# Weighing and adding the gathered expert rows on ScalarE and GpSimd instead of VectorE

### What does this kernel compute?

```python
x = L0_attn_x                                    # (16, 256, 128)
x = x + 0.5 * _L0_ffn_ref(_layernorm(x), ...)    # 8 experts, the best 2 of each row, GELU
x = x + _L0_attn_ref(_layernorm(x), ...)         # RoPE, causal softmax
x = x + 0.5 * _L0_ffn_ref(_layernorm(x), ...)
# inside the expert block, with G, I = top_k(sigmoid(x @ Wg), 2):
# out[n] = sum over k of G[n, k] * y[I[n, k]][n]
```

### What was edited?

VectorE's `combine` is gone. ScalarE multiplies the four gathered blocks by their gates in place (`weighted`, at n = 0 of the turn), and GpSimd adds them to x in two operations over both row blocks (`combine`, after its gathers and before the other work of the turn). VectorE's `statistics` waits for GpSimd's sum. ScalarE's `rows_out` moves from n = 0 to n = 2, and `high_rows` from n = 2 to n = 4.

```diff
--- before.py
+++ after.py
@@ -228,7 +228,7 @@
 
         at = {n: sem(f"at_{n}") for n in (
             "xa", "xaT", "xaTc", "qkv", "vtmp", "vext", "rot", "hi", "lo", "qkT", "qkTc", "S", "max",
-            "qmT", "qmTc", "ST", "exp", "PV", "Oc", "OT", "att", "attT", "attTc", "wo", "xadd", "yg0", "yg1", "stats", "dev")}
+            "qmT", "qmTc", "ST", "exp", "PV", "Oc", "OT", "ygs", "comb", "att", "attT", "attTc", "wo", "xadd", "yg0", "yg1", "stats", "dev")}
         s_xc = [sem(f"s_xc{c}") for c in range(NC)]
         s_const = sem("s_const")
         s_half = [sem(f"s_half{n}") for n in range(2)]
@@ -524,6 +524,13 @@
                     deviation_pow(pool, st, stats2[:, 1 - par, :, :], [ln_s[:, k, :] for k in range(4)],
                                   mean_s[:, 1 - par, :], rstd_s[:, 1 - par, :], shift_s[:, 1 - par, :], 4).then_inc(at["dev"], 1)
 
+                def combine(b, par):
+                    xt = x[:, 2 * b:2 * b + 2, :]
+                    pool.wait_ge(at["ygs"], b + 1)
+                    st.did(pool.tensor_tensor(xt, xt, yg[:, par, :, 0, :], ALU.add))
+                    st.wait()
+                    pool.tensor_tensor(xt, xt, yg[:, par, :, 1, :], ALU.add).then_inc(at["comb"], 1)
+
                 def low_rows(i):
                     ts = slice(2 * i, 2 * i + 2)
                     pool.wait_ge(rt["high"], i + 1)
@@ -553,6 +560,8 @@
                             deviate(b, par)
 
                     rows()
+                    if has(3):
+                        combine(b + 3, 1 - par)
                     if has(-2):
                         low_rows(b - 2)
                     for m, i in enumerate(sent_in(b)):
@@ -1000,6 +1009,15 @@
                     act.activation(xnT[:, 0, 0:2, :, :].rearrange("p a b c -> p (a b c)"), row_bank(i)[:, :].bitcast(F16)[:, 0:4 * P],
                                    ACT.Copy).then_inc(rt["Tc"], 1)
 
+                def weighted(b, par):
+
+                    act.wait_ge((at["yg0"], at["yg1"])[par], 64 * (b // 2 + 1))
+                    for t in range(2):
+                        for kk in range(TOPK):
+                            ins = act.activation(yg[:, par, t, kk, :], yg[:, par, t, kk, :], ACT.Copy,
+                                                 scale=gate[:, kk, 2 * b + t:2 * b + t + 1])
+                    ins.then_inc(at["ygs"], 1)
+
                 def merged_back(b):
                     act.wait_ge(at["attT"], b)
                     wait(act, "wo", b - 1)
@@ -1019,9 +1037,11 @@
                             act.activation(xaT[:, :], bank[5][:, 0:L], ACT.Copy).then_inc(at["xaTc"], 1)
                         if back and n == 3:
                             merged_back(b)
-                        if has(-2) and n == 0:
+                        if has(3) and n == 0:
+                            weighted(b + 3, 1 - par)
+                        if has(-2) and n == 2:
                             rows_out(b - 2)
-                        if has(-2) and n == 2:
+                        if has(-2) and n == 4:
                             high_rows(b - 2)
                         if has(-2) and n == 9:
                             rows_back(b - 2)
@@ -1190,20 +1210,11 @@
                 def row(t):
                     return x[:, bass.ds(t, 1), :].rearrange("p a d -> p (a d)")
 
-                def combine(b, par, n):
-
-                    dve.wait_ge((at["yg0"], at["yg1"])[par], 64 * (n + 1))
-                    for kk in range(TOPK):
-                        for t in range(2):
-                            tt = 2 * b + t
-                            ins = dve.scalar_tensor_tensor(out=row(tt), in0=yg[:, par, t, kk, :], scalar=gate[:, kk, bass.ds(tt, 1)],
-                                                           in1=row(tt), op0=ALU.mult, op1=ALU.add)
-                        st.did(ins)
-                        st.wait()
-
                 def statistics(b, par, has):
 
                     wait(dve, "dev", b + 2)
+                    if has(3):
+                        dve.wait_ge(at["comb"], b + 4)
                     if has(-1):
                         dve.wait_ge(at["xadd"], b)
                     for n, k in ((0, 3), (2, -1)):
@@ -1408,8 +1419,6 @@
                             rope(b + 2, n // 2 - 2)
                         if front and n in (8, 9):
                             low(b + 2, par, n - 8)
-                        if has(3) and n == 3:
-                            combine(b + 3, 1 - par, pair(3))
                         if has(-2) and n == 11:
                             evacuate(b - 2)
                         if n in todo:
```

### Where does the old version spend its time?

The page is one execution under the profiler, slowest core; times in us unless marked ns, Lnnn a source line. Parts: engine busy times, 40 slices in busy tenths (PEclk is TensorE's granted clock), DMA queues, the critical chain, the costliest instruction groups (busy, mean ns, idle before and its releaser), DMA issues.

```text
span 799.9 us, 20206 instructions
## 1 busy us (share of the span) xinstructions
PE 591.1 (74%) x6573; PEld 406.0 (51%) x6606; DVE 608.0 (76%) x1514; ACT 376.7 (47%) x823; POOL 458.1 (57%) x623
## 2 busy tenths in 40 slices
PE   0411299999952799999898989899881399999920
PEld 0401278888851345444454545454431288888810
DVE  6999558878843768788888888888636289999925
ACT  1540044445421156766666666666541144455523
POOL 6463677777607523444465656444576058888844
PEclk9999999999995589999999999999855599999975
DMA  8070023333511000000011111100111223223136
GB/s 251 1 210 0 18 64 82 84 81 87 78 37 38 16 12 15 21 22 22 22 37 32 37 32 38 31 22 22 34 51 59 82 68 87 82 84 84 60 130 212
DMA packets 54323, 48.89 MB, mean 61 GB/s; under 512 B 7536, under 2 KB 45456, under 8 KB 54224
## 3 DMA queue, kind: packets, MB, share of 16 engines
q1 hardware_dynamic: 45136, 28.93, 12.6%
q0 software_dynamic: 9088, 18.66, 9.0%
HBM read 25.77 MB, written 19.70 MB: 57 GB/s over the span
## 4 chain that ended last, share of the span: by engine, by line
PE 51%; DVE 28%; issue 7%; ACT 4%; DMA 3%; POOL 3%; SPq 1%; DVEq 0%; POOLq 0%; ACTq 0%
PE bank L940 6%; DVE q_s L1187 5%; PE bank L939 5%; PE bank L925 5%; PE bank L927 5%; PE bank L926 5%; PE bank L941 4%; DVE slab L1528 3%; PE bank L914 2%; PE bank L672 2%; PE bank L696 2%; PE bank L796 2%; DVE rot L1378 2%; DVE stage L1374 2%; DVE stats L1212 2%
## 5 line engine op out<-in xcount | busy, mean ns | idle before, releaser
L1107 ACT ACTIVATE hid<-bank,b_c 128x256 f32<-128x256 f32 x312 | 122.2, 474 | 194.3 <-PE bank L927 194.3
L1187 DVE TENSOR_REDUCE q_s<-bank 128x2 f16<-128x512 f32 (+1 forms) x192 | 131.5, 693 | 35.2 <-PE bank L678 19.1
L1015 ACT ACTIVATE hid<-bank 128x512 f32<-128x512 f32 x192 | 113.7, 593 | 56.4 <-PE bank L669 30.6
L939 PE MATMUL bank<-w_hl,hid_hl 128*128 x624 | 123.8, 224 | 8.6 <-DVE ys L1595 7.5
L600 POOL DMA_INDIRECT y_table<-ys,slab x78 | 100.4, 1287 | 48.6 <-DVE slab L1569 24.6
L940 PE MATMUL bank<-w_hl,hid_hl 128*128 x624 | 121.6, 224 | 0.3
L941 PE MATMUL bank<-w_hl,hid_hl 128*128 x624 | 120.4, 222 | 0.0
L593 POOL DMA_INDIRECT xs<-xn_table,idx x78 | 95.1, 1220 | 30.4 <-issue 16.5
L1588 DVE TENSOR_TENSOR hid_hl<-hid,hid_hl 128x1024 f16<-128x1024 f32 x78 | 95.6, 1225 | 2.7
L925 PE MATMUL bank<-xT,w_hl 128*128 128x256 f16 x312 | 88.6, 284 | 5.0 <-DVE xT L1579 5.0
L926 PE MATMUL bank<-xT,w_hl 128*128 128x256 f16 x312 | 88.6, 284 | 0.0
(11 more groups left out here) (274 smaller groups left out, 1380.6 us busy)
## 6 DMA issues: line engine op xcount, KB each, us to landing
xs<-region SPq DMA_DIRECT2D x39, 129.0 KB, 2.2
y_table<-ys SPq DMA_DIRECT2D x39, 128.0 KB
w_hl<-y_table SPq DMA_DIRECT2D x16, 256.0 KB, 5.3
x<-in_L_attn_x SPq DMA_DIRECT2D x4, 512.0 KB, 6.4
stage<-in_L_ffn_W SPq DMA_DIRECT2D x2, 1024.0 KB, 7.0
xn_table<-slab SPq DMA_DIRECT2D x4, 512.0 KB, 5.9
slab<-slab SPq DMA_DIRECT2D x16, 128.0 KB
out<-x SPq DMA_DIRECT2D x8, 256.0 KB, 3.7
```

Of the source, the lines that this page charges most:

```text
L939: pe.matmul(dst, hh[0], w[0], start=(ft == 0), stop=False)
L1015: act.activation(pr[:, j % 2, part, :], bank[2 + n % 2][:, :], ACT.Exp, scale=SC).then_inc(at["exp"], 1)
L1107: ins = act.activation(hid[:, u, ft, :], bank[2 * u + ft // 2][:, (ft % 2) * TILE:(ft % 2 + 1) * TILE], ACT.Gelu_apprx_tanh, bias=b1_c[:, ...
L1187: dve.tensor_reduce(dst, bank[n % 2][:, :].rearrange("p (g k) -> p g k", g=ng), AX.X, ALU.max, negate=True).then_inc(at["max"], 1)
```

### How fast was the old version?

| what | value |
|---|---|
| median of 3 runs | 799.87 us (798.86 to 802.72) |
| the profiled execution | 801.62 us, its span 799.9 us |
| TensorE (PE) matmul busy | 591.1 us, 74% |
| VectorE (DVE) busy | 608.0 us, 76% |
| ScalarE (ACT) busy | 376.7 us, 47% |
| GpSimd (POOL) busy | 458.1 us, 57% |
| 400 to 560 us (steady turns): PE / DVE / ACT / POOL busy | 143.84 / 139.41 / 107.78 / 86.81 of 160.00 us |
| granted TensorE clock there | 1.00 |

### Did it help?

Run time went up by 0.83%.

The changed kernel took 807.04 us (median; 799.07 to 809.65), the kernel before 799.87 us: a ratio of 1.0083, with an interval of 1.0044 to 1.0122. It is slower by about 6.6 us. Executions of one kernel scatter by 10 us and more, so the costs are read from the traces, stretch by stretch, and times in attention are counted from its first gather (238.13 us before, 235.96 us after). Outside attention the two profiled executions differ too, by 2.17 us less ahead of it and 1.17 us more behind it, where the change edits nothing.

The account below looks back on a forecast made before the run. It took GpSimd to bound the start, and TensorE, waiting for ScalarE's exponential, the steady turns. 3.0 (start) + 2.8 (11 turns) + 2.0 (two turns before) - 1.2 (last three) = +6.6 us: 805.5 us, range 797 to 812.

Parts of the forecast that it names:

- The start: Start of attention, before anything overlaps: GpSimd's adds ahead of the statistics lengthen the path, +3.0 us in all.
- In the first turn: Start of attention: two adds with their wait, VectorE's row statistics of 0.48 us and two hand-overs, +2.1 us.
- the two adds: GpSimd's adds of 128x256 at the start: 0.65 us each, 1.4 us for two with their wait.
- In the second: Next turn of the start, where GpSimd already waited for VectorE: about +0.9 us.
- the 1.0 us that GpSimd waited anyway: Second of the two starting turns: GpSimd already waited 1.0 us for VectorE, so less is lost there.
- VectorE's relief: Steady turns: VectorE gives up 1.27 to 1.61 us of weighing, of which only 0.25 us a turn comes back.
- ScalarE's delay: Steady turns: weighings replace the normalisation, exponential 0.5 us later; net +0.25 in each of 11 turns, +2.8 us.
- The two first turns with scores, 0 and 1: Two turns before the steady ones, with no normalisation yet: +1.0 us each, +2.0 us.
- The last three turns: End of attention: these turns only lose the normalisation ahead of the exponential, -0.4 us each, -1.2 us.
- The rival: Turns: VectorE, not TensorE, sets the pace; 0.6 us or more a turn gained, about 793 us; faster 0.22.

### Why was the prediction right in its total, and where its steps missed?

The forecast was 805.5 us (+0.7%), the measurement 807.04 us (+0.83%, interval 0.44 to 1.22%). The main cause is that both new places of the work lie on the path to the end, while the old one, VectorE in the steady turns, had little of it. Two costs are shown. GpSimd's adds at the start of attention, where nothing overlaps, delay the second normalised x by 3.62 us; with VectorE weighing and adding in those two turns only, this delay is gone and the kernel takes 0.9969 (0.9930 to 1.0008) of the time before. (In the profiled executions 2.89 us of the difference to the changed kernel are a shorter turn 0, the first with scores, by TensorE's clock. With these two turns alone as in the change, the delay is 3.61 us in the trace and the ratio 1.0050, with an interval from 0.9999, so the whole time bears this cost out only weakly.) And ScalarE's weighings delay an exponential in every steady turn; put alone into the kernel before, with the normalisation moved on as in the change, they lengthen the twelve turns that run at the full clock by 2.02 us of 236.73, against 2.15 us for the whole change.

**The start was forecast at +3.0 us; it is +3.62.** In the first turn the sum nearly held: 2.1 us forecast, 2.15 measured, with 1.54 us and not 1.4 for the two adds. In the second, 0.9 was forecast and 1.47 measured. The forecast's own terms, 2.1 less the 1.0 us that GpSimd waited anyway, make 1.1; the rest is the two adds, estimated from a longer one at 1.4 us together, which took from 256.38 to 258.15, 1.77 us. The first of them took 0.97 us where such an add otherwise takes 0.73; it ran beside VectorE's add of the rotary embedding. (The small operations behind the adds are eleven, not ten; the sum does not use their number.)

**That VectorE's relief gives back 0.25 us a turn on top of ScalarE's delay was wrong.** Alone, the relief is worth about that on average: with the weighing and adding left out and nothing moved, twelve turns took 2.67 us less, 0.22 each, though nothing in turns 1, 2, 3 and 5 and about 0.5 in turns 7, 8, 9 and 11. But the two do not add. With ScalarE's part alone in the kernel before, the twelve turns take 238.75 us while VectorE still has its work; in the changed kernel, where it has been relieved as well, 238.88. GpSimd's adds do not hide a gain there: in 300 to 542 us neither VectorE nor TensorE waits for GpSimd. What shows is the chain that ended last. In the kernel before, the weighing and adding held 4.4% of it between 330 and 537 us; with ScalarE's part alone, the same work holds none of it, and VectorE's share falls from 47.8% to 23.8% while TensorE's rises from 32.0% to 47.3%. So behind the late exponential the path runs through TensorE, and time freed on VectorE turns into waiting for scores: 16.7 us in 330 to 560 us in the changed kernel, where VectorE waited 1.9 before. The two paths had been close all along: the 4.4% are 9.1 us, and leaving the work out was still worth only 2.67, since the chain then runs through TensorE's projection (7.9% of it instead of 1.4%).

**ScalarE's delay had the right mechanism and the wrong size.** The weighings were to bring the exponential of step 1 0.5 us later; four of them take 1.27 us and the normalisation in whose place they stand 0.87, which makes 0.4, and by that much TensorE's wait grew, from 0.33 to 0.73 us, in each of turns 2 to 12. Less the 0.25 for VectorE's relief, 0.25 a turn was forecast as the net loss, 2.8 us over these turns. They took 1.62 us more: turns 2 to 6 each 0.26 to 0.41 us, the later even ones 0.16 to 0.30, while turns 7, 9 and 11 got shorter by 0.54, 0.16 and 0.16. They got shorter with ScalarE's part alone too (0.55, 0.16, 0.17), so VectorE's relief is not needed for it, though with its work left out they are shorter as well (0.57, 0.56, 0.50); with only the start changed, turn 7 alone got shorter, by 0.37. What shortens them was not isolated.

**The two first turns with scores, 0 and 1, which have no normalisation yet, were forecast at +1.0 us each.** Turn 1 took 0.53 us more. The 1.0 is about all of the 1.27 us of weighing, less the 0.25 for VectorE's relief; but the exponential had time to spare, and TensorE's idle time ahead of the job that needs it grew only from 0.21 to 0.73 us. Turn 0 took 0.82 us more, but it varies from 18.70 to 23.24 us with the return of TensorE's clock, so nothing can be read from it.

**The last three turns were forecast to give back 1.2 us; they gave 0.21.** Turns 13 and 14 got 0.12 us shorter each: of the 0.87 us of normalisation taken away from in front of the exponential, only 0.12 had reached TensorE, whose idle time fell from 0.33 to 0.21. So in turns 1, 13 and 14 the turn lost or gained the change of TensorE's wait, not the length of the job ahead of the exponential. Timelines of TensorE's weight loads, for turns 1 and 13; before:

```profile
305.11 0.10 PEld L653 LDWEIGHTS bank<-mask_kq,ident_b 128*128 128x128 bf16 x1 [0.21 <-issue]
...
540.54 0.10 PEld L653 LDWEIGHTS bank<-mask_kq,ident_b 128*128 128x128 bf16 x1 [0.33 <-ACT hid L1015]
```

After:

```profile
307.95 0.10 PEld L662 LDWEIGHTS bank<-mask_kq,ident_b 128*128 128x128 bf16 x1 [0.73 <-ACT hid L1033]
...
544.88 0.10 PEld L662 LDWEIGHTS bank<-mask_kq,ident_b 128*128 128x128 bf16 x1 [0.21 <-issue]
```

That the forecast sum of 6.6 us and the 6.42 us by which attention ended later in the traces agree is luck, since these misses cancel: too little at the start (3.0 for 3.62), too much in turns 0 and 1 (2.0 for 1.35) and in turns 2 to 12 (2.8 for 1.62), and too much given back at the end (1.2 for 0.21). In a second profiled execution of the changed kernel attention ended 3.96 us later than before and not 6.42, because of TensorE's clock in turn 0 and in the last three turns.

**The rival, that VectorE paces the turns and the change gains 0.6 us or more in each, falls.** With VectorE's whole weighing and adding left out, twelve turns took 2.67 us less and not 7 us or more.

**Moving the normalisation on was needed.** With it put back between the weighings and the exponential, TensorE waits 1.50 us a turn for the exponential, and the turns at the full clock take another 0.71 to 0.77 us each; with two turns in which the clock fell, the twelve take another 11.28 us.

The Trainium skill, in "Perfetto Trace Analysis" under "Optimizing Scalar/DVE Operations", says that moving work from VectorE to ScalarE or even GpSimd may make sense if VectorE is saturated. Here VectorE was busy 87.73 of 100 us, not saturated, and with TensorE at 90.00 beside it, freed time turned into waiting.

### What carries over to other kernels?

When work moves to an engine with idle time, look at what stands next in that engine's own order: ScalarE was busy only 67% of the steady turns (67.24 of 100 us), yet 1.27 us put ahead of one exponential lengthened nine of the twelve measured at the full clock. Price such a job by the time that the next one has to spare: of these 1.27 us only 0.52 reached TensorE in a turn that had nothing there before. Price the first turns of a pipeline apart, since each hand-over there adds in full; here two turns cost more (3.62 us) than the twelve after turn 0 (2.15 us). A row on the critical chain is worth no more than its distance to the next path, and leaving the work out altogether measures that distance (0.22 us a turn for 1.3 to 1.6 us of work).

### What did the runs show of the hardware?

TensorE's clock came back at a different time in executions of one kernel: turn 0 of the changed kernel, the first with scores, took 21.59 us at a mean granted clock of 0.75 in one and 23.24 us at 0.70 in another, with VectorE busy 12.63 and 12.64 us. Such a stretch can hide or feign a gain of several microseconds, so turns at the full clock are the better ruler. The clock can also fall between them: with the normalisation put back, TensorE waited 1.50 us in each of eleven turns, and in two of these the granted clock was 0.50 and 0.51 for some 3.4 us, and these two turns were 2.28 and 2.24 us longer than in the changed kernel where the others were 0.71 to 0.77; why it fell in these two was not isolated.

An add on GpSimd ran longer while VectorE had an add of two operands in SBUF under way. The timeline of the changed kernel's second turn:

```profile
256.24 0.53 DVE L1389 TENSOR_TENSOR rot<-stage 128x256 f32<-128x256 f32 x1
...
256.38 0.97 POOL L530 TENSOR_TENSOR x<-x,yg 128x256 f32<-128x256 f32 x1
...
257.43 0.72 POOL L532 TENSOR_TENSOR x<-x,yg 128x256 f32<-128x256 f32 x1
```

GpSimd's add took 0.97 us and not 0.72, and VectorE's 0.53 us where the same one takes 0.42 us in the next step. In all four profiled executions with GpSimd's adds at the start this add took 0.96 to 0.97 us. The Trainium skill, in "SBUF — State Buffer" under "SBUF: two separate sides", says that VectorE with two inputs in SBUF and a GpSimd instruction that reads SBUF exclude each other from a shared pair of ports, so that the one that starts later waits. GpSimd's add started later and got longer, which agrees; VectorE's add started first and got longer too, by 0.11 us, which does not. No run separated this from other reasons.
